# First attention layer: operands stored and staged in two groups of head pairs, the last x chunk loaded on two queues, the first feed-forward network paced

## The chip, the cores and the metric

The kernel runs on all eight NeuronCores of one Trainium2 chip (cores 0 to 3 are one die, 4 to 7 the other). Layer 0 is computed whole on every core; in layer 1 each core owns 256 of the 2,048 queries. The metric is the device time of the slowest core in microseconds (us). The profile is of one execution, on the slowest of its cores, which is core 6. Engines: PE (TensorE matmul), PEld (its weight loads), DVE (VectorE), ACT (ScalarE), POOL (GpSimd), SP (SyncE, which issues most DMAs).

## The reference

Only layer 0 is touched by the change. It is causal attention with 16 heads of 8 columns over 2,048 tokens of 128 columns, plus a feed-forward network ("the network" below) on the same normalised input:

```python
xn = layernorm(x)                                    # [2048, 128]
q, k, v = split(xn @ Wqkv + bqkv)                    # 16 heads, 8 columns each
s = einsum('bthd,bshd->bhts', q, k / sqrt(8)) + causal_mask
attn = einsum('bhts,bshd->bthd', softmax(s), v) @ Wout + bout
h = bitlinear(xn, w_fc) + gate * (xn @ v.T @ fast_b.T @ u.T)   # [2048, 512]
r = relu(h)
ffn = bitlinear(r * r, w_proj)                       # [2048, 128]
x = x + attn + ffn
...                                                  # layer 1: two more attentions and a mixture of experts
```

## The kernel before

**Front of layer 0** (`layer0_front`, lines 105 to 400). x comes in four chunks of 512 tokens, in the order `TOKENS = (3, 0, 1, 2)`, by `x_load`: places 0 and 2 on SP's queue, 1 and 3 on ACT's. DVE takes statistics and normalises, PE transposes into `cols` and projects. There are eight projected units u, listed in `PROJECTED`: q of chunk 3, then k of chunks 3, 0, 1, 2 (these five are the first `LATE`), then q of chunks 2, 1, 0. ACT moves each unit out of PSUM twice, DVE and ACT split it into three bf16 parts. SP then sends a unit through DRAM: `write` (three DMAs, line 94) stores the parts of all 128 rows, that is of all eight head pairs; `stage` (two DMAs, line 102) waits until its unit is stored and brings the rows back as 48-row operands into `qs` or `ks`. In SP's program a unit's stage stands behind the next unit's write. The last three units are split by DVE between units of the attention (`split_late`, `between={7, 14, 21}`).

**Attention** (`Plan`, lines 455 to 644, and `attention`, line 671). A job is (query chunk cq, quarter j of the heads); the chunks come in the order 3, 2, 1, 0 with j = 0 to 3 each, so there are 16 jobs. Job j of a chunk uses head pairs 2j and 2j + 1 alone. A job has
- "max" units: scores of one query tile against one key chunk (PE, L799, with the causal corner L809), reduced to row maxima by DVE (L996) straight from PSUM; two PSUM slots, so PE's unit u waits for DVE's unit u - 2. A job of chunk 3 has 30 of them, of chunk 2 22, of chunk 1 14, of chunk 0 6. The keys come in the order (cq, 0, 1, ...);
- a "turn", which sends the negative maxima through a small DMA into the operands (L815, L1021, L772), after which its scores can start;
- "scores": PE (L857), exponential by ACT (L928), four to a group of 128 keys, in a ring of three PSUM banks; a "product" (L879) for each group; then "move" (ACT, L949) and "norm" (PE, L820). After j = 3 a chunk also has "flip" (L825) and "proj" (L842, added to x by DVE at L1049).

The network has 32 units in a fixed order, for chunks 3, 2, 1, 0: four "up" (PE L890, ACT L938, POOL L972) and then four "down" (PE L896, ACT L943, POOL L978). They use the scores' ring of banks and the whole PE array. Ups need the special unit "fc" (ternary weights turned and combined, L829 to L830), downs need "pr" (L834).

**Order.** One planner (`merge`, line 476) writes a single order for PE ahead of time with its own clock model in ns; every engine runs its share of this order, in order. `arrives` gives the time at which it supposes that a q or k chunk is staged, or that "fc" and "pr" may run. While no job's scores can run yet, the planner puts a network unit wherever no max unit is due. Once scores can run, it takes one only where the chosen work lies more than `GAP` = 700 ns behind, and what is left of the network goes to the end. When the attention of layer 0 is over, all engines meet (line 757) before layer 1 starts (DVE L1109, line 1216 on SP).

Of the kernel before, what the change touches and what calls it, by code (L numbers as in the profile page):

```python
# [13 lines left out]
P = 128  # L14
# [3 lines left out]
H, D = 16, 8  # L18
HQ = 4
NQ = H // HQ  # L20

CH = 512
NC = S // CH
TC = CH // P
# [16 lines left out]
Q_RUNS = ((0, False, 3), (1, False, 2), (2, False, 1))  # L41
K_RUNS = ((0, True, 3), (0, True, 2), (0, True, 1))
# [46 lines left out]
def write_parts(sp, parts_dram, parts, runs, stored):  # L89

    place = 0
    for part, rising, count in runs:
        src = parts[:, part:part + count] if rising else parts[:, part:part + 1].to_broadcast([P, count, parts.shape[2]])
        sp.dma_start(parts_dram[:, place:place + count], src).then_inc(stored, 16)
        place += count

def stage_parts(sp, rows_of, parts_dram, chunk, staged):

    by_half = parts_dram.rearrange("(a b d) r t -> b (d r) a t", b=2, d=D)  # L100
    for half in range(2):
        sp.dma_start(rows_of(half, slice(64 * half, 64 * half + SCORE_ROWS), chunk), by_half[half]).then_inc(staged, 16)

def layer0_front(core, ps, c, x_chunks, first_weights, others, weights, qs, ks, rows_of, ones, wqkv, bias, bias_v, bout, w_fc,
# [7 lines left out]
    ident = c["ident"]  # L113
# [21 lines left out]
    stored = [core.sem(f"p0_stored{u}") for u in range(U)]  # L135
# [6 lines left out]
    def columns_of(n):  # L142
        return slice(n * CH, (n + 1) * CH)
# [4 lines left out]
    def x_load(queue, place):  # L148
        queue.dma_start(*x_chunks[TOKENS[place]]).then_inc(x_landed[TOKENS[place]], 16)

    def sync(sp):
        x_load(sp, 0)
        for dst, src in first_weights:
            sp.dma_start(dst, src).then_inc(first_landed, 16)
        x_load(sp, 2)
        for dst, src in weights:
            sp.dma_start(dst, src).then_inc(w_landed, 16)
        for dst, src in others:
            sp.dma_start(dst, src).then_inc(landed, 16)

        for half in range(2):
            sp.dma_start(ks[64 * half + SCORE_ROWS:64 * half + SCORE_ROWS + SHIFT_ROWS], ones).then_inc(ones_placed, 16)

        def write(u):
            y, n = PROJECTED[u]
            sp.wait_ge(split, u + 1)
            write_parts(sp, parts_dram[y, :, :, columns_of(n)], parts[:, u], K_RUNS if y else Q_RUNS, stored[u])

        def stage(u):
            y, n = PROJECTED[u]  # L170
            sp.wait_ge(stored[u], STORED)
            stage_parts(sp, rows_of[y], parts_dram[y, :, :, columns_of(n)], n, (k_staged if y else q_staged)[n])

        for u in range(LATE):
            write(u)
            if u:
                stage(u - 1)
        stage(LATE - 1)
        for u in range(LATE, U):
            write(u)  # L180
            stage(u)
        sp.wait_ge(ones_placed, 32)

    def scalar(act):
        x_load(act, 1)
# [214 lines left out]
    return programs, tern_made, biased, late, [(sem, STORED) for sem in stored]  # L400
# [57 lines left out]
class Plan:  # L458
# [17 lines left out]
    def merge(self):  # L476
# [105 lines left out]
        while s < len(groups) * SB or m < len(groups) or first or special or others or network:  # L582
# [9 lines left out]
            elif "others" in now and before != "scores":  # L592
                take = "others"
            elif "scores" in now and (before == "product" or before == "scores" and s % 2):
# [41 lines left out]
            else:  # L636
# [10 lines left out]
HALVES = 2  # L647

ORDER = (3, 2, 1, 0)
TOKENS = (3, 0, 1, 2)  # L650
PROJECTED = ((0, 3), (1, 3), (1, 0), (1, 1), (1, 2), (0, 2), (0, 1), (0, 0))
# [6 lines left out]
             {("q", 3): 0, ("k", 3): 3000, ("k", 0): 9000, ("k", 1): 15000, ("k", 2): 21000,  # L658
              ("q", 2): 35000, ("q", 1): 45000, ("q", 0): 55000, "fc": 8000, "pr": 16000},
# [11 lines left out]
def attention(nc, core, ps, tag, plan, c, qs, ks, values, masks, wo, base, out, q_staged, k_staged, probs, probs_free=(),  # L671
# [85 lines left out]
    with nc.Block() as block:  # L757
# [20 lines left out]
        def _(pe):  # L778
            q_here, k_here = set(), set()
# [3 lines left out]
            def unit(u):  # L783
# [914 lines left out]
def build(nc, a, out):  # L1698
    with ExitStack() as outer:
# [10 lines left out]
        q_staged = [[core.sem(f"q{y}_staged{n}") for n in range(NC if y == 0 else 1)] for y in range(2)]  # L1710
        k_staged = [[core.sem(f"k{y}_staged{n}") for n in range(NC)] for y in range(2)]

        def rows_in(q):
            return [lambda half, rows, n: q[rows, n], lambda half, rows, n: ks[rows, :, n * CH:(n + 1) * CH]]

        def full(sems):
            return [(sem, STAGED) for sem in sems]
# [10 lines left out]
        with ExitStack() as ctx0:  # L1728
# [26 lines left out]
                w_fc, w_proj, fbT, v, x, xn, cols, tern, m1, values, parts, parts_dram, q_staged[0], k_staged[0])  # L1755

            def next_layer_loads(sp):
# [6 lines left out]
                      wo, x, x, full(q_staged[0]), full(k_staged[0]), probs, parts_stored, next_layer_loads, before=front, base_ready=(biased, 1),  # L1764
# [4 lines left out]
        with ExitStack() as ctx1:  # L1769
# [19 lines left out]
            with ExitStack() as early:  # L1789
# [17 lines left out]
                    by_token, pick, blocks, heads, ident, x, x_own, values, parts_dram, q_parts_dram, q_staged[1], k_staged[1])  # L1807
# [3 lines left out]
                          wo, norms.xn_own, hid_own, full(q_staged[1]), full(k_staged[1]), probs1, more_loads=router_loads,  # L1811
# [76 lines left out]
```

## Time and profile before

| | |
|---|---|
| time, median of 3 runs | 688.76 us (686.47 to 689.08) |
| the profiled execution | 687.06 us |
| span of its slowest core, 6 | 685.2 us (spans of the eight: 672.0 to 685.2) |
| granted clock, mean of core 6 | 0.900 (of the eight: 0.900 to 0.924) |
| PE busy | 596.9 us, 87% |
| DVE busy | 506.6 us, 74% |
| ACT busy | 403.0 us, 59% |
| POOL busy | 122.3 us, 18% |

The shares are means over stages with different limits, so the rows below go by stage: the front and layer 0's first job (0 to about 90 us), the later jobs (90 to 474), the end of layer 0 (474 to 485.6) and layer 1 (from 485.6), which the change leaves alone.

### The profile page before, as it was taken

To read this page: it belongs to the slowest core of one execution; us is meant where nothing else is said; L and a number is where in the kernel's file an instruction comes from. 1 tells how busy PE (TensorE), PEld (TensorE's weight loads), DVE (VectorE), ACT (ScalarE), POOL (GpSimd) and SP (SyncE) were. 2 spreads that over 40 slices of the span, in tenths; PEclk is the share of its full clock that TensorE was granted. 3 is DMA by queue.
4 is the path that set the end of the run, shared out by engine and by line. 5 is a ranking of instruction groups with operands and counts; after the bars stand their busy time and mean duration, and the time that the engine had idled before them with its cause. 6 is when DMAs were issued, how large, how long until landed. Compare 5 with 4: busy or idle time off the path is not lost. (4 is left out here: it accounts for less than half of the span.)

```text
span 685.2 us, 12665 instructions; the slowest of 8 cores (672.0 to 685.2 us)
## 1 busy us (share of the span) xinstructions
PE 596.9 (87%) x4978; PEld 260.6 (38%) x4978; DVE 506.6 (74%) x780; ACT 403.0 (59%) x911; POOL 122.3 (18%) x167
## 2 busy tenths in 40 slices
PE   4679889999999999999999999989775249999698
PEld 1424432323222333232333344424644004456497
DVE  5778799899999988988888888551485267991254
ACT  3512158788877877888887787554135004665342
POOL 3764220101010011010011112243553000000000
PEclk9968799999999999999999999956998556999699
DMA  5995700000000000000000000000559950000000
GB/s 134 263 238 119 148 1 1 2 1 1 1 2 1 1 1 2 1 2 2 2 1 1 2 3 2 2 1 0 174 115 226 273 128 2 2 4 2 1 1 9
DMA packets 35540, 32.11 MB, mean 47 GB/s; under 512 B 7156, under 2 KB 33924, under 8 KB 35220
## 3 DMA queue, kind: packets, MB, share of 16 engines
q1 hardware_dynamic: 31560, 26.05, 15.8%
q10 hardware_dynamic: 3920, 5.24, 2.6%
q8 instruction: 40, 0.66, 0.4%
q14 instruction: 20, 0.16, 0.1%
HBM read 21.17 MB, written 9.96 MB: 45 GB/s over the span
## 5 line engine op out<-in xcount | busy, mean ns | idle before, releaser
L996 DVE TENSOR_REDUCE a_part_max<-psum 128x2 f32<-128x1024 f32 (+3 forms) x336 | 379.2, 1170 | 60.7 <-PE psum L809 36.6
L928 ACT ACTIVATE a_probs<-psum 128x512 f32<-128x512 f32 (+8 forms) x768 | 335.1, 521 | 137.2 <-PE psum L857 73.9
L879 PE MATMUL psum<-a_probs,values 128*9 128x512 f32 (+15 forms) x1792 | 180.9, 479 | 2.1 <-POOL a_probs L960 1.7
L857 PE MATMUL psum<-qs,ks 50*128 50x512 bf16 (+3 forms) x640 | 166.6, 362 | 6.4 <-ACT a_probs L928 3.8
L799 PE MATMUL psum<-ks,qs 48*128 48x512 bf16 (+3 forms) x640 | 135.8, 359 | 10.6 <-DVE a_part_max L996 6.4
L857 PEld LDWEIGHTS psum<-qs,ks 50*128 50x128 bf16 x640 | 45.8, 94 | 159.3 <-ACT a_probs L928 139.3
L960 POOL TENSOR_SCALAR_AFFINE_SELECT a_probs<-a_probs 128x512 f32<-128x512 f32 x64 | 40.8, 638 | 330.1 <-ACT a_probs L928 329.7
L799 PEld LDWEIGHTS psum<-ks,qs 48*128 48x128 bf16 x640 | 35.6, 94 | 52.7 <-DVE a_part_max L996 32.4
L879 PEld LDWEIGHTS psum<-a_probs,values 128*9 128x9 f32 x1792 | 27.4, 89 | 56.6 <-issue 40.5
L799 PE MATMUL psum<-ks,qs_own 48*128 48x512 bf16 x96 | 24.2, 472 | 27.8 <-issue 15.6
L809 PE MATMUL psum<-future,rows 64*128 64x128 bf16 (+2 forms) x384 | 36.2, 218 | 0.0
L1025 DVE RECIPROCAL a_rden<-psum 128x16 f32<-128x16 f32 (+1 forms) x20 | 4.9, 247 | 37.2 <-PE psum L820 37.1
L809 PEld LDWEIGHTS psum<-future,rows 64*128 64x128 bf16 x384 | 25.6, 96 | 8.3 <-issue 0.5
L938 ACT ACTIVATE hidden<-psum 128x512 f32<-128x512 f32 x16 | 9.6, 597 | 29.6 <-PE psum L890 29.6
L857 PE MATMUL psum<-qs_own,ks 50*128 50x256 bf16 (+15 forms) x256 | 25.7, 235 | 0.0
L820 PEld LDWEIGHTS psum<-ident,a_ctx_rows 128*128 128x128 f32 x144 | 19.7, 210 | 12.4 <-DVE a_part_max L996 8.0
L820 PE MATMUL psum<-ident,a_ctx_rows 128*128 128x36 f32 x144 | 21.7, 298 | 1.4 <-ACT a_ctx_rows L949 1.1
L890 PE MATMUL psum<-cols,fcT 128*128 128x512 f32 x32 | 22.6, 796 | 0.0
L943 ACT COPY a_down_out<-psum 128x128 f32<-128x128 f32 x16 | 4.2, 265 | 30.1 <-PE psum L896 30.1
L896 PE MATMUL psum<-projT,hidden 128*128 128x128 f32 x128 | 21.0, 319 | 1.0 <-DVE x L1049 0.8
L1622 ACT ACTIVATE moe_silu<-psum 128x256 f32<-128x256 f32 x24 | 9.0, 383 | 20.1 <-PE psum L1603 14.3
L1627 POOL TENSOR_SCALAR n_var<-n_var 128x2 f32<-128x2 f32 x1 | 0.2, 219 | 115.0 <-DVE n_var L1672 115.0
(206 smaller groups left out, 561.9 us busy)
## 6 DMA issues: line engine op xcount, KB each, us to landing
ks<-parts SPq DMA_DIRECT2D x16, 384.0 KB, 8.1
parts<-a_probs SPq DMA_DIRECT2D x8, 384.0 KB, 3.1
qs<-parts SPq DMA_DIRECT2D x8, 384.0 KB, 6.1
parts<-a_probs SPq DMA_DIRECT2D x8, 256.0 KB, 3.6
gates<-in_tables SPq DMA_DIRECT2D x1, 2048.0 KB, 9.7
parts<-parts SPq DMA_DIRECT2D x4, 384.0 KB, 5.5
gates<-in_wg ACTq DMA_DIRECT2D x1, 1536.0 KB, 12.5
ups<-in_wu ACTq DMA_DIRECT2D x1, 1536.0 KB, 18.5
```

Of the source, the lines that this page charges most:

```text
L799: ins = pe.matmul(ps[:, bank + half, m * w:(m + 1) * w], qs[rows(half, False), cq, 2 * j + pr, i * P:(i + 1) * P], ks[rows(half, False), 2 ...
L809: ins = pe.matmul(ps[:, bank + half, 0:len(prs) * w].rearrange("p (m w) -> p m w", w=w)[:, :, masked + after:], c["rows64"][these, part], ...
L820: ins = pe.matmul(ps[:, bank, i * HR:(i + 1) * HR], ctx_rows[:, n % 2, i * P:(i + 1) * P], heads_of_rows, start=True, stop=True)
L857: ins = pe.matmul(bank[:, m, skip:W], ks[rows(half, True), 2 * j + pr, t * P:(t + 1) * P], qs[rows(half, True), cq, 2 * j + pr, skip:W], s ...
L879: ins = pe.matmul(ps[32 * g:32 * g + D + 1, O0, skip:W], values[:, t, HQ * j + g, :], probs[:, k % RING, g % 2, g // 2, skip:W], start=(t ...
L890: ins = pe.matmul(ps[:, bank_of(b), :], fcT[:, what * P:(what + 1) * P], cols[:, n * CH:(n + 1) * CH], start=True, stop=True)
L896: ins = pe.matmul(ps[:, bank_of(b), 0:P], relu[:, g, what * P:(what + 1) * P], projT[:, g, :], start=(g == 0), stop=(g == G - 1))
L928: act.activation(probs[:, k % RING, half, prs[0]:prs[-1] + 1, skip:W], ps[:, bank_of(b), :].rearrange("p (h q) -> p h q", h=HB)[:, :, skip:W],
L938: act.activation(relu[:, g, :], ps[:, bank_of(e), :], ACT.Relu).then_inc(exped, 1)
L960: pool.affine_select(out=corner, in_=corner, compare_op=ALU.is_ge, fill=0.0, base=0, pattern=[[0, 2], [0, 2], [1, masked]], channel_multip ...
L996: dve.tensor_reduce(part_max[live, b, :, kc].rearrange("p (h m i) -> p h m i", h=2, m=2)[:, :, prs[0]:prs[-1] + 1, i], ps[live, bank:bank ...
L1622: act.activation(silu[:, u % G, :], ps[:, u % G, 0:OWN], ACT.Silu).then_inc(silued, 1)
```

## The change

1. A unit is stored and staged in two groups, `PAIRS`: pairs 0 and 1 (32 rows, a quarter of the bytes), and pairs 2 to 7 (96 rows). Each group has semaphores of its own, and a max unit waits only for the group of its job. SP's order is rewritten: the first groups of q and k of chunk 3 go first, the second groups trail by two units.
2. The first x chunk to be used (place 0, token chunk 3, the last of x) is loaded in halves, one on SP's queue and one on ACT's.
3. The planner's due times change, and a rule, `PACE`, lets it take a network unit right behind a max unit while the network's share lies behind the scores' share.

```diff
+EVERY_PAIR = slice(0, H // 2)
-def write_parts(sp, parts_dram, parts, runs, stored):
+def write_parts(sp, parts_dram, parts, runs, stored, pairs=EVERY_PAIR):
-    place = 0
+    place, rows = 0, slice(2 * D * pairs.start, 2 * D * pairs.stop)
...
+        sp.dma_start(parts_dram[rows, place:place + count], src).then_inc(stored, 16)
...
-        sp.dma_start(rows_of(half, slice(64 * half, 64 * half + SCORE_ROWS), chunk), by_half[half]).then_inc(staged, 16)
+        sp.dma_start(rows_of(half, slice(64 * half, 64 * half + SCORE_ROWS), chunk, pairs), by_half[half][:, pairs]
+                     ).then_inc(staged, 16)
...
-        x_load(sp, 0)
+        x_load(sp, 0, slice(0, TC // 2))
...
-        for u in range(LATE):
-            write(u)
-            if u:
-                stage(u - 1)
-        stage(LATE - 1)
+        write(0, 0)
+        write(1, 0)
+        stage(0, 0)
+        stage(1, 0)
+        for u in range(2, LATE):
+            write(u, 0)
+            write(u - 2, 1)
+            stage(u, 0)
+            stage(u - 2, 1)
+        for u in range(LATE - 2, LATE):
+            write(u, 1)
+            stage(u, 1)
         for u in range(LATE, U):
-            write(u)
-            stage(u)
+            for part in range(2):
+                write(u, part)
+            for part in range(2):
+                stage(u, part)
         sp.wait_ge(ones_placed, 32)
 
     def scalar(act):
+        x_load(act, 0, slice(TC // 2, TC))
         x_load(act, 1)
         x_load(act, 3)
...
-            dve.wait_ge(x_landed[n], 16)
+            dve.wait_ge(x_landed[n], 16 if place else 32)
...
+            elif "network" in now and before == "max" and (len(self.network) - len(network)) * PACE * len(groups) * SB < len(self.network) * s:
+                take = "network"
             elif "scores" in now and (before == "product" or before == "scores" and s % 2):
                 take = "scores"
...
+PACE = 0.6
+PAIRS = (slice(0, 2), slice(2, H // 2))
...
-             {("q", 3): 0, ("k", 3): 3000, ("k", 0): 9000, ("k", 1): 15000, ("k", 2): 21000,
-              ("q", 2): 35000, ("q", 1): 45000, ("q", 0): 55000, "fc": 8000, "pr": 16000},
+             {("q", 3): 0, ("k", 3): 3000, ("k", 0): 6000, ("k", 1): 9000, ("k", 2): 13000,
+              ("q", 2): 35000, ("q", 1): 45000, ("q", 0): 55000, "fc": 16000, "pr": 24000},
...
-                    if cq not in q_here:
-                        pe.wait_ge(*q_staged[cq])
-                        q_here.add(cq)
-                    if kc not in k_here:
-                        pe.wait_ge(*k_staged[kc])
-                        k_here.add(kc)
+                    for here, staged in ((q_here, q_staged[j][cq]), (k_here, k_staged[j][kc])):
+                        if staged not in here:
+                            pe.wait_ge(*staged)
+                            here.append(staged)
```

## Rows read from the trace of the kernel before

**Rows 1.** Windows of core 6: length, busy us (instructions) by engine, PEclk, DMA share, GB/s.

```profile
35.76:88.52 52.76, 44.96 (x186) 20.69 (x181) 42.36 (x42) 8.97 (x20) 25.15 (x24) 0.74 0.71 155
46.00:55.00 9.00, 9.00 (x14) 2.38 (x15) 6.80 (x8) 1.79 (x3) 3.11 (x3) 0.51 0.75 162
100.00:205.00 105.00, 103.18 (x814) 28.84 (x809) 99.69 (x102) 86.67 (x183) 7.68 (x12) 1.00 0.01 1
205.00:331.00 126.00, 122.38 (x986) 38.82 (x982) 111.41 (x121) 102.66 (x220) 10.19 (x16) 0.97 0.01 2
443.00:474.00 31.00, 28.21 (x157) 8.23 (x156) 10.29 (x52) 16.21 (x45) 11.21 (x18) 0.52 0.00 1
```

**Rows 2.** Timeline of core 6's front: start, length, work, [idle before, releaser].

```profile
4.98 0.87 DVE L284 BATCH_NORM_STATS2 n_st<-x 128x6 f32<-128x128 f32 x4 [4.98 <-DMA x<-in_x]
...
35.27 0.29 PE L799 MATMUL psum<-ks,qs 48*128 48x128 bf16 x4 [1.40 <-ACT a_probs L195]
```

**Rows 3.** Timeline of core 5, PE, the first max unit.

```profile
33.80 0.29 PE L799 MATMUL psum<-ks,qs 48*128 48x128 bf16 x4 [2.00 <-DMA ks<-parts]
```

**Rows 4.** Timeline of core 6 in the first job: fc, an up, max units behind ups.

```profile
43.76 0.69 DVE L1034 COPY fcT<-psum 128x512 f32<-128x512 f32 x1 [2.08 <-PE psum L830]
...
50.92 2.07 PE L890 MATMUL psum<-cols,fcT 128*128 128x512 f32 x2
...
53.58 1.23 DVE L996 TENSOR_REDUCE a_part_max<-psum 128x2 f32<-128x1024 f32 x1 [1.32 <-PE psum L799]
...
85.81 1.23 DVE L996 TENSOR_REDUCE a_part_max<-psum 128x2 f32<-128x1024 f32 x1 [0.15 <-PE psum L799]
```

**Rows 5.** Timeline of core 6: job 4's turn on DVE, job 3's move on ACT.

```profile
231.01 0.21 DVE L1021 COPY a_max_rows<-psum 32x128 bf16<-32x128 bf16 x1 [0.36 <-PE psum L815]
...
249.63 0.65 ACT L949 COPY a_ctx_rows<-psum 128x512 f32<-128x512 f32 x1
```

**Rows 6.** Waits of core 6, 205 to 331 us: total, times, longest.

```profile
ACT a_probs L928 <- PE psum L857: 22.9, 46, 1.7
...
PE psum L857 <- ACT a_probs L928: 1.7, 8, 0.3
```

**Rows 7.** Timeline of core 6 at the end of layer 0.

```profile
463.74 1.89 PE L820 MATMUL psum<-ident,a_ctx_rows 128*128 128x36 f32 x8
...
470.68 2.07 PE L890 MATMUL psum<-cols,fcT 128*128 128x512 f32 x2
...
475.33 0.98 PE L820 MATMUL psum<-ident,a_ctx_rows 128*128 128x36 f32 x8
...
479.75 0.69 DVE L1049 TENSOR_TENSOR x<-psum,x 128x512 f32<-128x512 f32 x1 [1.31 <-PE psum L842]
...
484.65 0.45 POOL L978 TENSOR_TENSOR x<-a_down_out,x 128x128 f32<-128x128 f32 x1 [0.44 <-ACT a_down_out L943]
```

**Rows 8.** Timeline of core 6, SP: the three stores of one unit.

```profile
60.64 1.57 SPq L94 DMA_DIRECT2D parts<-a_probs  x3
```

**Rows 9.** Timeline of core 6, PE: products with a flip, a proj and neither between.

```profile
253.16 1.04 PE L879 MATMUL psum<-a_probs,values 128*9 128x512 f32 x8
254.13 0.66 PE L825 MATMUL psum<-ident,a_ctx_tok 128*128 128x128 f32 x4
...
255.47 1.05 PE L879 MATMUL psum<-a_probs,values 128*9 128x512 f32 x8
256.45 1.16 PE L842 MATMUL psum<-wo,a_ctx_cols 128*128 128x128 f32 x8
...
258.29 1.04 PE L879 MATMUL psum<-a_probs,values 128*9 128x512 f32 x8
...
260.24 1.05 PE L879 MATMUL psum<-a_probs,values 128*9 128x512 f32 x8
```

**Rows 10.** Timeline of core 6: a down among max units, the last down's copy.

```profile
426.49 1.16 PE L896 MATMUL psum<-projT,hidden 128*128 128x128 f32 x8
...
430.68 0.27 ACT L943 COPY a_down_out<-psum 128x128 f32<-128x128 f32 x1 [1.23 <-PE psum L896]
```

More of the change, by code:

```diff
@@ L86, in dram, with stage_parts @@
         return self.nc.dram_tensor(name, shape, dt, kind="Internal").ap()
-def write_parts(sp, parts_dram, parts, runs, stored):
-    place = 0
+EVERY_PAIR = slice(0, H // 2)
+def write_parts(sp, parts_dram, parts, runs, stored, pairs=EVERY_PAIR):
+    place, rows = 0, slice(2 * D * pairs.start, 2 * D * pairs.stop)
     for part, rising, count in runs:
-        src = parts[:, part:part + count] if rising else parts[:, part:part + 1].to_broadcast([P, count, parts.shape[2]])
-        sp.dma_start(parts_dram[:, place:place + count], src).then_inc(stored, 16)
+        src = (parts[rows, part:part + count] if rising else
+               parts[rows, part:part + 1].to_broadcast([rows.stop - rows.start, count, parts.shape[2]]))
+        sp.dma_start(parts_dram[rows, place:place + count], src).then_inc(stored, 16)
         place += count
-def stage_parts(sp, rows_of, parts_dram, chunk, staged):
+def stage_parts(sp, rows_of, parts_dram, chunk, staged, pairs=EVERY_PAIR):
     by_half = parts_dram.rearrange("(a b d) r t -> b (d r) a t", b=2, d=D)
     for half in range(2):
-        sp.dma_start(rows_of(half, slice(64 * half, 64 * half + SCORE_ROWS), chunk), by_half[half]).then_inc(staged, 16)
+        sp.dma_start(rows_of(half, slice(64 * half, 64 * half + SCORE_ROWS), chunk, pairs), by_half[half][:, pairs]
+                     ).then_inc(staged, 16)
 def layer0_front(core, ps, c, x_chunks, first_weights, others, weights, qs, ks, rows_of, ones, wqkv, bias, bias_v, bout, w_fc,
@@ L134, in layer0_front @@
         core.sem(f"p0_{n}") for n in ("mm", "moved", "high", "rested", "middle", "v_ready", "v_moved", "kb", "split"))
-    stored = [core.sem(f"p0_stored{u}") for u in range(U)]
+    stored = [[core.sem(f"p0_stored{u}_{part}") for part in range(2)] for u in range(U)]
     w = [w_fc[:], w_proj[:].rearrange("p (g d) -> p g d", g=G)]
@@ L399, in layer0_front @@
     late = [split_late(u) for u in range(LATE, U)]
-    return programs, tern_made, biased, late, [(sem, STORED) for sem in stored]
+    return programs, tern_made, biased, late, [(sem, STORED) for both in stored for sem in both]
 SRING, RING = 3, 4
@@ L778, in _ @@
         def _(pe):
-            q_here, k_here = set(), set()
+            q_here, k_here = [], []
             if before:
@@ L1709, in build, with full @@
         q_parts_dram = core.dram("q_parts", (P, PRODUCTS, OWN), BF16)
-        q_staged = [[core.sem(f"q{y}_staged{n}") for n in range(NC if y == 0 else 1)] for y in range(2)]
-        k_staged = [[core.sem(f"k{y}_staged{n}") for n in range(NC)] for y in range(2)]
+        q_staged, k_staged = ([[core.sem(f"{what}0_staged{n}_{part}") for part in range(2)] for n in range(NC)] for what in "qk")
+        q1_staged, k1_staged = [core.sem("q1_staged")], [core.sem(f"k1_staged{n}") for n in range(NC)]
         def rows_in(q):
-            return [lambda half, rows, n: q[rows, n], lambda half, rows, n: ks[rows, :, n * CH:(n + 1) * CH]]
-        def full(sems):
-            return [(sem, STAGED) for sem in sems]
+            return [lambda half, rows, n, pairs: q[rows, n, pairs],
+                    lambda half, rows, n, pairs: ks[rows, pairs, n * CH:(n + 1) * CH]]
+        def full(sems, j):
+            return [(sem[min(j, 1)] if j is not None else sem, STAGED) for sem in sems]
         def tokens(ap):
@@ L1763, in build @@
                       (lambda these, part, i, kc, w: c["future"][these, part], None),
-                      wo, x, x, full(q_staged[0]), full(k_staged[0]), probs, parts_stored, next_layer_loads, before=front, base_ready=(biased, 1),
+                      wo, x, x, [full(q_staged, j) for j in range(NQ)], [full(k_staged, j) for j in range(NQ)], probs, parts_stored, next_layer_loads, before=front, base_ready=(biased, 1),
                       network=(cols, fcT, projT, hidden, tern, m1, uT, gate, tern_made), aside=norms.early(),
```

21 lines of the change are left out of this document (11 added, 10 removed).

## The prediction

> **What bounds the kernel now.** I read the windows by stage first, then the waits of each stage, then timelines where a wait began or ended.
>
> The first job has no scores to overlap with. Between its first and its last maxima lie 52.76 us, of which DVE works 42.36 [rows 1]; the other 10.4 us are waits for PE. Most of them come from the network units that PE runs between max units. At 1.2 GHz an up takes 2.07 us, and the max unit behind it reaches DVE 1.32 us late; at 2.4 GHz it is late by only 0.15 [rows 4]. The mean granted clock was 0.74 there [rows 1]. The unit "fc" costs DVE 2.08 us of waiting [rows 4].
>
> The first max unit started when ACT had moved the last projected unit, not when a DMA landed [rows 2]. On core 5 it did wait for the staged keys, 2.00 us [rows 3]. Core 6, the slowest, is the one that counts.
>
> From 100 to 205 us DVE is the bound, 99.69 of 105 us, and PE is nearly as full [rows 1]. From 205 us on the bound is PE. Job 4's turn was made at 231.01, but the scores of job 3 held PE and ACT until 249.63, so the maxima were 18.6 us ahead [rows 5]. ACT waited 22.9 us for PE's scores between 205 and 331, and PE only 1.7 us for ACT [rows 6]. What is added to PE there moves the end of the layer.
>
> The end is a tail. The last four ups run among the last job's steps, and the last four downs after its "proj": DVE adds proj by 480.44, and POOL's last addition ends at 485.10 [rows 7]. Only then can the engines meet and start layer 1.
>
> **The change part by part**, against the profiled execution, 687.06 us; the median shown is 1.70 us above it.
>
> *Stores and stages in two groups.* The same bytes go out in twice the DMAs: ten for a unit instead of five, so 25 more on SP for the five early units. Three stores take SP 1.57 us [rows 8], or 0.53 each, so 13 us more of issuing, between about 16 and 60 us. Behind them on SP stand only later stages, whose users come much later: second groups are for job 1, after 88 us, and q of chunk 2 for job 4. The first groups are a quarter of the bytes and go ahead. On core 6 this gives nothing, because ACT releases the first unit [rows 2]; if that cover were gone, the gain would be core 5's 2.00 us [rows 3], which is the other bound. I take 0.
>
> *x in halves.* The front starts on the first chunk, at 4.98 us [rows 2], and everything up to the first max unit hangs on it. The halves can save between nothing and the 0.87 us that its four statistics take [rows 2], since the second chunk must then be there too; ACT's own chunk is issued one DMA, about 0.5 us, later. I take -0.4. The Trainium skill, "DMA: Bandwidth & Descriptors", section "Issuing engines are not separate DMA queues", says that DMAs of all queues share the same 16 engines and that a second queue saves issue time only; by that rule this term is nearer 0 and the sum below 0.4 higher.
>
> *Due times.* The planner counts 1,131 ns for a full max unit (64 + 1,024/0.96). The six units of key chunk 3 run from 3,000 to about 9,400 of its time, so at 16,000 seven of key chunk 0 are out: "fc" comes after 13 max units instead of after 6. Followed on, four ups come after it, then "pr", four downs, four ups, and four downs and two ups around the turn. That makes 18 network units before the first score, where the same rules gave 21.
> In time: DVE's work stays 42.4 us. Its waits become 2.1 for fc; about 3 for four ups at 1.2 GHz (of 4 x 1.32, since the second late split, some 1.9 us of DVE, falls on the first two); about 1 for pr; 8 x 0.15 for the rest at 2.4 GHz. That is 7.3 instead of 10.4, so -3.1; one down now stands ahead of the turn at 2.4 GHz and gives back some 0.5. I take -2.5. Bounds: at 2.4 GHz throughout, 10.4 - 0.5 - 13 x 0.15 = 8 saved; with all twelve at 1.2 GHz the waits are 12 x 1.32 + 3.1 = 18.9, so 8.5 lost.
>
> *Pacing.* There are 160 groups, 640 scores, 32 network units; the rule takes the unit after d are done when s > 12d. With 18 done nothing happens until s = 217, in job 3 (s = 192 to 255, about 206 to 250 us). The other 14 then follow one to every three groups up to s = 373, in job 6. So 14 units, six ups and eight downs, go into the stretch in which PE is the bound, and none into 100 to 205.
> The price of one: a product followed by a proj of 1.16 us comes 2.82 us before the next product, one without comes 1.95 before (three scores and one max unit in both), so 0.87; a flip of 0.66 us makes 2.31, so 0.36 [rows 9]. A down takes 1.16 us [rows 10], like the proj. I take 0.87 for a down and 0.77 for an up at 2.4 GHz, by its length: 8 x 0.87 + 6 x 0.77 = 11.6. The bounds are 14 x 0.36 = 5.0 and 14 x 1.16 = 16.2, the whole operation without overlap. ACT and POOL do the same steps as before; ACT has room there (102.66 of 126 us [rows 1]), and what is queued behind a network exponent is a score's, which lies in the price.
> Taken away: three downs among job 13's maxima at 426 to 431 us, after the last of which ACT had waited 1.23 us [rows 10]. By the price above -2.6 (0 to -3.7, three times 1.23).
> At the end, the 4.66 us after proj (485.10 - 480.44) go, and the four ups no longer stand ahead of product, norm, flip and proj. The clock was 0.52 from 443 to 474 [rows 1] and rose just behind those ups: the norm took 1.89 us before and 0.98 after [rows 7]. Without them norm, flip and proj may run at 1.2 GHz, 0.91 + 0.66 + 1.16 = 2.7 us more [rows 7, 9]; what the ups held up there, at most part of one 2.07, comes back. I take the two as nearly even: -4.7 (-3.7 to -6.2).
>
> *Sum:* 0 - 0.4 - 2.5 + 11.6 - 2.6 - 4.7 = +1.4 us, so 688.5 for an execution like the profiled one, and 690.2 against the median.
>
> **Rivals.** About 0.5%, 3.4 us, is what a measurement of this kernel can tell from no change.
>
> A, the forecast: the gains of the first job and the end pay for the paced units; within 0.5%, 687 to 692. Chance 0.37.
>
> B, slower: PE has no slack at all from 205 us on, and a paced unit costs its 1.16 us, 16.2 in all, with the end at 1.2 GHz (-3.7) and the downs worth 2: 0 - 0.4 - 2.5 + 16.2 - 2 - 3.7 = +7.6, so 696. It decides from about 1.0 us a unit. For it: PE's 1.7 us of waiting [rows 6]. Against it: the proj and flip intervals. Chance 0.33.
>
> C, faster: the units are mostly absorbed at the flip's 0.36, 5.0 in all: 0 - 0.4 - 2.5 + 5.0 - 2.6 - 5.5 = -6.0, so 683. For it: ACT's 22.9 us of waiting show that PE's order is not tight. Against: that time is PE's own work. Chance 0.15.
>
> D, faster by the clock in the first job: it stays at 2.4 GHz through the ups, and 8 us are saved instead of 2.5: -4.1, so 685. The Trainium skill, "TensorE: Matmul & The Clock Gate", section "Part 1: The HAM clock gate", has it that the slow clock is the resting state and steady work releases it. By that the dense run from fc on would lift it early. Against it: between 46 and 55 us PE was busy for all 9.00 us at a clock of 0.51 [rows 1]. Chance 0.15, of which I leave 0.03 to "same".
>
> E, the change does nothing that matters: the staging is hidden and the pace rule seldom finds a max unit ahead of a free bank, so units fall to the end again; 688 to 689. Its chance lies in A.
>
> **The numbers.** Predicted 690.2. A range from 681 (C and D in part together) to 698 (B, a little beyond) leaves out 2 in 10; A's own is 687 to 692. Faster 0.27, same 0.40, slower 0.33.
>
> **What would show it.** In the profile after: the first max unit at 34 to 35.3 us on core 6, released by ACT; fc behind 13 max units; job 0's turn some 3 us earlier, with the first-job clock near 0.7; ups and downs (L938, L943) spread over 206 to 330 us, 14 of them; job 6's move some 10 us later relative to job 0's turn; nothing of the network after the last proj, and layer 1 within 0.6 us of it. I am wrong if PE's order in the paced stretch is shorter or longer for a unit than 0.4 or 1.1 us, if the units run before 205 us, or if the first job ends more than 6 us earlier or 3 us later than before.

## The result and the profile after

The changed kernel takes 696.55 us (median of 8 executions, 691.04 to 736.09); the kernel before, run beside it, 688.35 (683.00 to 689.78). Three of the eight ran with the clock of a die lowered and are left out of the ratio: 1.0104, 95% interval 1.0054 to 1.0155. The change makes the kernel 1.0% slower, 7.2 us. The forecast was 690.2 in a range of 681 to 698; "within 0.5%" was its likeliest case, and it did not come.

The profiled execution took 699.38 us. Its slowest core, 6, is a poor witness: its second layer, which the change leaves alone, took 211.8 us there against 189 to 202 on the others. So I compare moments that all cores have, as means over the eight cores (start of the named instruction, for the last proj its end, in us from the start of the span; the kernels behind the second are the experiments below):

| kernel | turn of job 0 | move of job 0 | move of job 3 | move of job 7 | last proj done | layer 1 starts |
|---|---|---|---|---|---|---|
| before | 89.0 | 130.8 | 247.7 | 354.8 | 475.6 | 480.8 |
| after | 84.3 | 133.8 | 252.6 | 370.4 | 488.8 | 489.3 |
| e1, staging only | 87.6 | 132.6 | 249.7 | 357.2 | 478.6 | 483.8 |
| e2, planner only | 84.8 | 128.8 | 247.8 | 365.7 | 482.2 | 482.7 |
| e10, late stages after the turn | 84.5 | 128.0 | 247.1 | 365.0 | 481.7 | 482.2 |
| e11, e10 with early pace | 84.7 | 127.8 | 251.9 | 359.4 | 474.8 | 475.3 |
| before, 16 units (e5) | 86.5 | 130.5 | 248.2 | 355.4 | 472.3 | 472.8 |
| after, 16 units (e4) | 84.5 | 134.4 | 248.0 | 357.1 | 472.0 | 472.6 |
| due times, 16 units (e12) | 84.6 | 127.2 | 241.3 | 350.4 | 467.8 | 468.3 |

From before to after, stage by stage: -4.7 us up to job 0's turn, +7.7 from there to job 0's move, +1.9 to job 3's, +10.7 to job 7's, -7.1 to the start of layer 1; +8.5 in all. The +7.7 is the stage that nothing in the prediction speaks of.

Core 6's windows after, against [rows 1] (the first job, the stretch in which DVE is the bound, the paced stretch). The columns are the stretch and its length, then busy us of PE, PEld, DVE, ACT and POOL with their instructions, the granted clock, the DMA share and GB/s:

```profile
35.76:88.52 52.76, 39.40 (x217) 17.75 (x216) 47.14 (x51) 6.91 (x16) 21.82 (x21) 0.77 0.81 190
100.00:205.00 105.00, 101.40 (x799) 29.34 (x792) 99.12 (x101) 86.48 (x183) 9.28 (x14) 1.00 0.01 1
205.00:331.00 126.00, 124.02 (x1014) 42.50 (x1009) 110.70 (x118) 100.52 (x212) 18.62 (x28) 1.00 0.01 1
```

DVE is fuller in the first job (47.14 of 52.76 in place of 42.36). From 205 to 331 us PE is at 124.02 in place of 122.38, and at a granted clock of 1.00 in place of 0.97: more work got through there, and the moves still came later.

Core 6's front and first turn, against [rows 2, 4] (timeline: start, length, work, [idle before, releaser]):

```profile
3.56 0.87 DVE L300 BATCH_NORM_STATS2 n_st<-x 128x6 f32<-128x128 f32 x4 [3.56 <-DMA x<-in_x]
...
35.66 0.29 PE L817 MATMUL psum<-ks,qs 48*128 48x128 bf16 x4 [1.40 <-issue]
...
54.54 0.69 DVE L1052 COPY fcT<-psum 128x512 f32<-128x512 f32 x1 [2.07 <-PE psum L848]
...
83.77 0.21 DVE L1039 COPY a_max_rows<-psum 32x128 bf16<-32x128 bf16 x1 [0.49 <-PE psum L833]
...
88.10 0.60 PE L875 MATMUL psum<-qs,ks 50*128 50x512 bf16 x3 [1.21 <-DMA qs<-a_max_rows]
```

x lands 1.42 us earlier, the first max unit starts 0.39 later, fc comes 10.8 us later, the turn 6.7 us earlier (90.51 before).

The same turn on core 5, an ordinary core: SP's queue, then PE and DVE, then windows.

```profile
59.11 0.80 SPq L106 DMA_DIRECT2D ks<-parts  x2
59.95 3.44 SPq L98 DMA_DIRECT2D parts<-a_probs  x6
65.38 2.71 SPq L106 DMA_DIRECT2D qs<-parts  x4
68.14 2.88 SPq L98 DMA_DIRECT2D parts<-a_probs  x6
74.20 1.86 SPq L106 DMA_DIRECT2D qs<-parts  x4
76.11 2.88 SPq L98 DMA_DIRECT2D parts<-a_probs  x6
82.67 2.07 SPq L106 DMA_DIRECT2D qs<-parts  x4
...
85.75 0.43 SPq L1779 DMA_DIRECT2D wf<-in_softmax_weights  x1
86.22 1.44 SPq L792 DMA_DIRECT2D qs<-a_max_rows  x2
```

```profile
83.71 0.21 DVE L1039 COPY a_max_rows<-psum 32x128 bf16<-32x128 bf16 x1 [0.49 <-PE psum L833]
...
93.22 3.64 DVE L1014 TENSOR_REDUCE a_part_max<-psum 128x2 f32<-128x1024 f32 x3 [4.92 <-PE psum L827]
...
91.55 1.03 PE L875 MATMUL psum<-qs,ks 50*128 50x512 bf16 x3 [4.72 <-DMA qs<-a_max_rows]
...
88.00:91.50 3.50, 0.00 (x0) 0.00 (x0) 0.30 (x1) 0.00 (x0) 0.00 (x0) 0.65 0.72 156
91.50:100.00 8.50, 8.45 (x42) 2.05 (x42) 5.21 (x5) 6.09 (x12) 0.00 (x0) 0.54 0.00 0
```

DVE has the maxima's rows ready at 83.92. Their two DMAs, 4 KB each, can be issued only at 86.22, because SP is still staging the last late q unit and then issues three loads for the next layer; and they land behind those transfers. PE stands still for 4.72 us; from 88 to 91.5 us the DMA engines move 156 GB/s. It comes back at half clock: for the next 8.5 us PE is busy 8.45 of them at a granted 0.54. Before, PE waited at most 0.4 us at this place. After, the cores 0 to 7 wait 8.4, 5.5, 4.8, 4.4, 5.5, 4.7, 1.2 and 5.0 us, 4.9 on the mean. I call this the hold. Core 6, with 1.2 us of it, starts layer 1 at 485.81, 0.18 us behind its own time before (485.63).

The paced stretch and the end on core 6, against [rows 6, 7] (waits: total, times, longest; then the timeline):

```profile
ACT a_probs L946 <- PE psum L875: 18.3, 42, 1.1
PE psum L875 <- ACT a_probs L946: 0.7, 3, 0.3
```

```profile
477.87 1.90 PE L838 MATMUL psum<-ident,a_ctx_rows 128*128 128x36 f32 x8 [0.79 <-ACT a_ctx_rows L967]
...
482.49 2.04 PE L860 MATMUL psum<-wo,a_ctx_cols 128*128 128x128 f32 x8 [0.88 <-DVE a_ctx_cols L1050]
...
484.57 0.69 DVE L1067 TENSOR_TENSOR x<-psum,x 128x512 f32<-128x512 f32 x1 [2.23 <-PE psum L860]
...
485.81 0.87 DVE L1127 BATCH_NORM_STATS2 n_st<-x 128x6 f32<-128x128 f32 x4 [0.54 <-PEq L777]
```

Sixteen network units, eight ups and eight downs, now run between 201.8 and 321.9 us on core 6. Nothing of the network stands after the last proj: layer 1 starts 0.55 us behind it. The last norm and proj do run at 1.2 GHz (1.90 and 2.04 us).

### The profile page after: what moved, and what is told of

Read it like the earlier page. It is cut to its first block and busy times, and to the rows that moved or that the text cites. A ratio compares the mean times of both kernels' runs of the same rounds, so it can differ in the third digit from the quotient of the medians.

```text
span 697.6 us, 12717 instructions; the slowest of 8 cores (677.9 to 697.6 us)
## 1 busy us (share of the span) xinstructions
PE 606.1 (87%) x4978; PEld 263.5 (38%) x4978; DVE 507.5 (73%) x780; ACT 404.7 (58%) x911; POOL 122.3 (18%) x167
## 5 line engine op out<-in xcount | busy, mean ns | idle before, releaser
L897 PE MATMUL psum<-a_probs,values 128*9 128x512 f32 (+15 forms) x1792 | 185.0, 489 | 1.6 <-ACT a_probs L946 1.2
L875 PE MATMUL psum<-qs,ks 50*128 50x512 bf16 (+3 forms) x640 | 160.6, 361 | 7.6 <-ACT a_probs L946 3.7
L817 PE MATMUL psum<-ks,qs 48*128 48x512 bf16 (+3 forms) x640 | 130.7, 360 | 14.5 <-DVE a_part_max L1014 10.3
L875 PEld LDWEIGHTS psum<-qs,ks 50*128 50x128 bf16 x640 | 43.9, 94 | 161.0 <-ACT a_probs L946 138.9
L897 PEld LDWEIGHTS psum<-a_probs,values 128*9 128x9 f32 x1792 | 27.1, 89 | 58.2 <-issue 40.5
L827 PE MATMUL psum<-future,rows 64*128 64x128 bf16 (+2 forms) x384 | 34.0, 218 | 0.0
L990 POOL TENSOR_TENSOR hidden<-hidden 128x512 f32<-128x512 f32 x16 | 16.6, 1040 | 64.6 <-ACT hidden L956 64.6
L875 PE MATMUL psum<-qs_own,ks 50*128 50x160 bf16 (+15 forms) x256 | 26.8, 253 | 0.0
L1680 DVE TENSOR_TENSOR moe_hidden<-psum,moe_silu 128x256 f32<-128x256 f32 x24 | 10.0, 424 | 14.4 <-ACT moe_silu L1640 14.4
L908 PE MATMUL psum<-cols,fcT 128*128 128x512 f32 x32 | 20.2, 717 | 0.0
## 6 DMA issues: line engine op xcount, KB each, us to landing
gates<-in_tables SPq DMA_DIRECT2D x1, 2048.0 KB, 10.7
```

Of the source, the lines that this page charges most:

```text
L817: ins = pe.matmul(ps[:, bank + half, m * w:(m + 1) * w], qs[rows(half, False), cq, 2 * j + pr, i * P:(i + 1) * P], ks[rows(half, False), 2 ...
L827: ins = pe.matmul(ps[:, bank + half, 0:len(prs) * w].rearrange("p (m w) -> p m w", w=w)[:, :, masked + after:], c["rows64"][these, part], ...
L875: ins = pe.matmul(bank[:, m, skip:W], ks[rows(half, True), 2 * j + pr, t * P:(t + 1) * P], qs[rows(half, True), cq, 2 * j + pr, skip:W], s ...
L897: ins = pe.matmul(ps[32 * g:32 * g + D + 1, O0, skip:W], values[:, t, HQ * j + g, :], probs[:, k % RING, g % 2, g // 2, skip:W], start=(t ...
L908: ins = pe.matmul(ps[:, bank_of(b), :], fcT[:, what * P:(what + 1) * P], cols[:, n * CH:(n + 1) * CH], start=True, stop=True)
L990: pool.tensor_tensor(relu[:, g, :], relu[:, g, :], relu[:, g, :], ALU.mult).then_inc(squared, 1)
```

## The experiments

The theory after the result: the loss has two parts, the hold, and paced units that cost more than they save elsewhere. The rivals: the planner alone is the whole loss, or the staging alone. All ratios are to the kernel before in the same call, with 95% intervals; 0.01 is 6.9 us. "L..." in the fences are lines of each kernel's own text; the diffs are shortened.

**e1, the staging and the x halves alone.**

```
-  ("k", 0): 6000, ("k", 1): 9000, ("k", 2): 13000, ... "fc": 16000, "pr": 24000
+  ("k", 0): 9000, ("k", 1): 15000, ("k", 2): 21000, ... "fc": 8000, "pr": 16000
-  elif "network" in now and before == "max" and (...) * PACE * ...: take = "network"
```

> The changed kernel with the due times of before and without the pacing: only the storing and staging in two groups of pairs and the halved first x chunk are left of the change. Theory of the plan (the loss comes from the sixteen paced network units): 0 to -1 us against before, ratio 0.998 to 1.001, first job's turn at 88 to 90 us on the mean of the cores as before. Rival, the staging is the cost (each unit of late q work takes twice the DMA issues, and the turn's small DMA stands behind them): +4 to +5 us, ratio about 1.007, with 4 us or more of PE wait for qs just after the first turn.

1.0012 (0.9983 to 1.0041). The staging alone costs nothing measurable. SP is late here too (its last late stage is issued at 78.8 us on core 5), but the turn comes at 87.6 and mostly finds the queue empty; the mean wait for qs is 1.7 us, and 5.3 on core 1.

**e2, the planner alone.** Staging and x loads of before, due times and pacing of after.

> The kernel before with only the changed planner: due times of the first job's units and the paced network; staging and x loads as before. Theory that the loss has two parts (paced units at some +12 to +14 us against gains of 12 us in the first job, the bank of downs and the tail; and 4 us from the turn's DMA held on SP by the staging): the hold is gone, the paced price stays, so +2 to +4 us, ratio 1.003 to 1.006, PE wait for qs after the first turn under 1.5 us. Rival, the plan alone is the whole loss: +6 us or more, ratio 1.009 or above.

0.9970 (0.9933 to 1.0007): level with before, or a little faster. Both of the expectation's ratios missed: the planner is not the loss, and the whole change lies 1.0104 - 0.9970 = 0.0134 (+-0.0063) above it, 9 us, more than the mean wait of the hold; e10 shows below that this is the hold. No core waits for qs. SP on core 5, with first score:

```profile
46.71 1.57 SPq L94 DMA_DIRECT2D parts<-a_probs  x3
...
71.15 1.57 SPq L94 DMA_DIRECT2D parts<-a_probs  x3
75.50 0.83 SPq L102 DMA_DIRECT2D qs<-parts  x2
...
77.36 0.43 SPq L1763 DMA_DIRECT2D wf<-in_softmax_weights  x1
85.24 1.44 SPq L775 DMA_DIRECT2D qs<-a_max_rows  x2
...
87.95 0.59 PE L860 MATMUL psum<-qs,ks 50*128 50x512 bf16 x3
```

With the staging of before SP starts the first late store at 46.71 us; after the change at 59.95. It has been idle for 7 us when the turn comes. So neither half is slow by itself: the staging makes SP 8 to 9 us later, the planner makes the turn 4 us earlier, and only together do they meet.

**e3, the turn's two DMAs of job 0 on ACT's queue.**

```
+  elif kind == "unit" and units[e] == ("turn", 0, None):
+      act.wait_ge(unit_used, e + 1)
+      for half in range(2): act.dma_start(qs[...], max_rows[...]).then_inc(max_loaded[0], 16)
```

> The changed kernel with the two small DMAs of job 0's turn issued by ACT, which has nothing to do there, in place of SP, whose queue is still staging. Theory that the hold on SP costs the whole kernel its 4.7 us: PE's wait for qs after the first turn falls from 4.7 to below 2.5 us and the time by 3 to 4.5 us against the changed kernel, ratio to before about 1.004 to 1.006. Rival, the hold lies beside work that has to be done anyway (DVE and the late units catch up in it): the wait shrinks, the milestone of the second job's end does not move by more than 1 us, ratio 1.009 to 1.011. Second rival, the hold is in the rings of the DMA engines and not in SP's queue: the wait stays above 4 us.

1.0046 (1.0015 to 1.0078), 0.0058 (+-0.0060) under the changed kernel, 4 us, at the edge of what the runs can tell. The wait falls from 4.9 to 3.4 us on the mean: it is below 1 us on two cores, and 4.9, 6.8 and 4.2 us on three. Core 5:

```profile
83.77 2.09 SPq L106 DMA_DIRECT2D qs<-parts  x4
...
84.86 1.80 ACTq L941 DMA_DIRECT2D qs<-a_max_rows  x2
...
91.97 1.03 PE L877 MATMUL psum<-qs,ks 50*128 50x512 bf16 x3 [4.24 <-DMA qs<-a_max_rows]
...
88.00:92.00 4.00, 0.03 (x2) 0.03 (x4) 1.20 (x2) 0.00 (x0) 0.00 (x0) 0.71 0.84 209
```

Issued at once, the two DMAs still take 5.3 us from the end of the issue to PE's start, and 209 GB/s go past from 88 to 92 us. So the time came out in the theory's band and the wait between theory and second rival: only three cores stay above the rival's 4 us. Both SP's order and the transfers already under way hold the turn; how the loss divides between them is not shown. The Trainium skill, "DMA: Bandwidth & Descriptors", section "Issuing engines are not separate DMA queues", says that DMAs started by several engines share the same 16 DMA engines; the trace agrees, with 4.24 us of wait in place of 4.72 on this core.

**e4 and e5, the network cut to its first 16 units,** in the changed kernel and in the kernel before. The network of token chunks 1 and 0 is left out, and the end of layer 0 waits only for the downs that are left.

```
-  for n in ORDER
+  for n in ORDER[:2]
```

> The changed kernel with the network of only the first two chunks of tokens (3 and 2): 16 of 32 units; the output lacks the network of chunks 1 and 0. All 16 run before the first score, so the sixteen paced units are absent and all else of the change stands. The difference to the changed kernel is the price of the sixteen in the paced stretch: at 0.85 us each 13.6 us (time about 683, ratio to before 0.991), at 1.16 us 18.6 us (678, 0.984), at 0.36 us 5.8 us (691, 1.003).

0.9836 (0.9787 to 0.9884): the sixteen paced units cost 0.0268 (+-0.0071), 18.4 us or 1.15 us each, in the kernel as changed.

> The kernel before with the network of only the first two chunks of tokens: 16 of 32 units; the output lacks the network of chunks 1 and 0. What goes is 4 units of the first job, 4 downs between there and 431 us, and 8 units of the tail. Theory that a unit costs PE's own time wherever it is put (the paced sixteen cost 1.15 us each, 18.4 us together, and the changed planner alone comes out level with before): 16 to 19 us less than before, ratio 0.972 to 0.977, and so 0.7 to 1.2 per cent faster than the changed kernel without its paced units. Rival, the old places were cheap (0.85 us a unit or less, as the account of the prediction had it with -9.8 us for the units taken away): 8 to 13 us less, ratio 0.981 to 0.988.

0.9863 (0.9821 to 0.9904): the same sixteen cost 9.4 us in their old places (five in the first job, three at 426 us, eight in the tail), 0.59 each. The theory, that a unit costs the same wherever it stands, is refuted; the rival, the prediction's own account of the units taken away (-9.8), is right.

**e12, the due times alone,** with the staging of before and the same 16 units.

> The staging and x loads of before, the due times of the change, and the network of only the first two chunks (16 of 32 units; the output lacks the network of chunks 1 and 0): no hold, no paced units, the due times alone. It differs from the changed kernel without its paced units by the staging and x loads only, and from the kernel before without the same units by the due times only. Theory that the hold costs its 7 us with or without paced units, and that the due times are worth as much: ratio 0.973 to 0.978 (0.9836 and 0.9863 for the two others), the turn of job 0 at 84 to 85 us and the start of the second layer 6 to 8 us earlier than in both. Rival, without paced units the scores catch up what the hold cost before job 3 ends: ratio 0.982 to 0.987, level with both.

0.9763 (0.9730 to 0.9796) and the turn at 84.6 us, as the theory had it; layer 1 starts 4.5 us earlier than in e5 and 4.2 earlier than in e4, less than its 6 to 8. Against e5 the due times are worth 0.0100 (+-0.0053), 6.9 us; against e4 the hold costs 0.0073 (+-0.0059), 5 us, without any paced unit. And without a hold the sixteen paced units cost 0.9970 - 0.9763 = 0.0207 (+-0.0050), 14.3 us, 0.89 each. The gain of the due times is only partly the first job: by the table e12 leads e5 by 1.9 us at job 0's turn, 3.3 at its move, 6.9 at job 3's move and 5.0 at job 7's. So the lead is made before about 245 us. Core 5's windows from 84 to 100 us and from 205 to 331 us, e5 and then e12:

```profile
84.00:100.00 16.00, 11.59 (x74) 3.86 (x78) 12.36 (x16) 5.47 (x11) 0.00 (x0) 0.61 0.03 12
205.00:331.00 126.00, 122.03 (x993) 38.70 (x989) 109.39 (x121) 99.62 (x214) 10.83 (x17) 0.96 0.01 2
```

```profile
84.00:100.00 16.00, 15.12 (x117) 4.78 (x113) 15.40 (x14) 12.06 (x24) 0.68 (x2) 1.00 0.01 2
205.00:331.00 126.00, 123.03 (x1011) 38.02 (x1011) 112.89 (x121) 105.31 (x225) 10.19 (x16) 1.00 0.01 2
```

Around the turn e5 runs at a granted clock of 0.61 and e12 at 1.00; from 205 us on it is 0.96 against 1.00 (0.98 against 1.00 on the mean of the cores). But e12 has a dip of its own where e5 has none: 0.96 against 1.00 from 130 to 205 us, on the mean. The dips have moved more than they have gone. Why they fall where they do was not tried, and what each is worth of the 6.9 us is not shown.

**e6, the changed kernel with a pace of 0.25,** so that the sixteen run before 205 us.

```
-  PACE = 0.6
+  PACE = 0.25
```

> The changed kernel with a pace of 0.25 in place of 0.6: the sixteen units fall at s = 84 to 160, in the stretch from 100 to 205 us in which DVE is busy 95% of the time and ends the waits. Theory that PE is as full as DVE there (3.8 to 4.0 of every 4 us): the price stays 1.0 to 1.2 us a unit, the turn of job 3 comes 10 us or more later than in the changed kernel and what follows earlier by the same, ratio to before 1.008 to 1.013. Rival, the units are hidden behind DVE there: 8 us or more less than the changed kernel, ratio 0.998 or below.

0.9978 (0.9944 to 1.0011), 0.0126 (+-0.0061) below the changed kernel, although the hold is still in (5.1 us on the mean). The rival is right: over e4 the sixteen cost 0.0142, 9.8 us, 0.61 each, in place of 18.4. DVE's stretch hides about half of a unit. That DVE is the bound there can be read from the waits of core 6 before, 100 to 205 us (total, times, longest):

```profile
PEld psum L799 <- DVE a_part_max L996: 14.1, 33, 0.6
DVE a_part_max L996 <- PE psum L809: 1.7, 5, 0.5
```

PE's weight loads wait for DVE there and DVE hardly for PE. From 205 to 331 us the same loads wait 5.4 us for DVE, and DVE 10.1 us for PE.

**e7, pacing late,** the kernel before with the pace rule at 0.95.

> The kernel before, its staging and due times kept, with the pacing alone at 0.95: 21 units early as before, the other eleven at s = 401 to 576, so that the tail after the last projection is empty. Theory that a unit costs PE 1.15 us among the scores: the eight of the tail, which cost 4.65 us there (0.58 each), cost 9.2 us now, so +3 to +5 us against before, ratio 1.005 to 1.008. Rival, ACT is the bound of these late jobs and hides them: -3 to -4.7 us, ratio 0.993 to 0.996.

1.0052 (1.0025 to 1.0079), +3.6 us, as the theory had it. Layer 1 starts 0.5 us behind the last proj in place of 5.2, and the scores end later by more than that.

**e8, the late q units stored and staged whole.**

```
-  for part in range(2): write(u, part)
-  for part in range(2): stage(u, part)
+  write_parts(sp, ..., stored[u][0])        # all pairs
+  stage_parts(sp, ..., q_staged[n][0])      # all pairs
```

> The changed kernel with the three late q units stored and staged whole, as before: three stores and two stages a unit on SP in place of six and four; the two groups of pairs stay for the first five units. Theory that SP's doubled issues for the late units make the backlog in which the turn's DMA and its ring wait (SP ends its staging at 86.2 us of core 5 now, at 77.8 with the staging of before): SP is through before the first turn at 84 us on most cores, PE's wait for qs there falls from 5 to below 1.5 us, and the time by 5 to 7 us against the changed kernel, ratio to before 0.996 to 1.002. Rival, the backlog comes from the five early units alone (SP starts the first late store at 60 us in place of 47): the wait stays above 3 us and the ratio above 1.005.

1.0122 (1.0077 to 1.0167); the wait is 7.0 us on the mean. My theory falls, the rival is right. Half the issues do not make SP faster here (core 5):

```profile
61.27 1.93 SPq L98 DMA_DIRECT2D parts<-a_probs  x3
67.79 0.83 SPq L106 DMA_DIRECT2D qs<-parts  x2
68.67 1.96 SPq L98 DMA_DIRECT2D parts<-a_probs  x3
78.31 1.92 SPq L106 DMA_DIRECT2D qs<-parts  x2
80.27 1.99 SPq L98 DMA_DIRECT2D parts<-a_probs  x3
87.59 0.83 SPq L106 DMA_DIRECT2D qs<-parts  x2
```

A late unit takes 7 to 12 us, of which SP issues for 3 to 4: each stage waits for its own store to land (4.6 to 7.7 us here), and the next store stands behind that stage. The backlog is already there at 61.27, from the five early units in two groups.

**e10, the late stages after the first turn.** Stores stay in place; stages and the next layer's loads move behind the turn's two DMAs.

```
   for u in range(LATE, U):
       for part in range(2): write(u, part)
-      for part in range(2): stage(u, part)
...
   sp.dma_start(qs[...], max_rows[...]).then_inc(max_loaded[n % 2], 16)
+  if n == 0: stage_late(sp); more_loads(sp)
```

> The changed kernel with the stages of the three late q units, and the three loads for the next layer behind them, issued after the first turn's two DMAs in place of before them; the late stores stay where they are (q of the other chunks is first needed by job 4's maxima, after 200 us). Theory that the turn's DMA waits behind these bulk transfers, in SP's order and in the rings: PE's wait for qs after the first turn falls from 5 to below 1 us on all cores, there is no drop of the clock behind it, the first score comes 4 us or more earlier, and the ratio to before is 0.994 to 1.001, that of the planner alone or below. Rival, the stores of the late units are enough for the hold: the wait stays above 2.5 us and the ratio above 1.004.

0.9968 (0.9934 to 1.0002), as expected: the planner's own level, 0.0136 (+-0.0061) below the changed kernel. No core waits for qs. Core 5:

```profile
62.11 10.85 SPq L98 DMA_DIRECT2D parts<-a_probs  x18
83.73 1.43 SPq L798 DMA_DIRECT2D qs<-a_max_rows  x2
85.21 5.78 SPq L106 DMA_DIRECT2D qs<-parts  x12
...
86.44 0.59 PE L884 MATMUL psum<-qs,ks 50*128 50x512 bf16 x3
...
88.00:100.00 12.00, 11.65 (x80) 2.76 (x80) 11.86 (x12) 10.66 (x23) 0.00 (x0) 1.00 1.10 179
```

The same bulk transfers now run at 179 GB/s under the scores, with PE busy 11.65 of 12 us at full clock (cores 3 and 6 still have a stretch at half clock behind the turn; from 88 to 100 us the mean of the cores is 0.93, in place of 0.62 in the changed kernel). Their volume costs nothing measurable; their place ahead of two small DMAs cost 9 us. Whether the late stages or the next layer's loads do the holding was not separated: e10 moves both.

**e9 and e11, the early pace without the hold:** e2 and e10 with PACE = 0.25.

> The staging and x loads of before with the changed planner and a pace of 0.25: neither the hold of the first turn's DMA nor paced units in a stretch where PE is the bound. Theory that the two costs are separate and add: the planner with a pace of 0.6 is at 0.997 of before, and the pace of 0.25 took 1.26 per cent off the changed kernel, so ratio 0.983 to 0.988 (675 to 679 us), job 3's turn some 9 us later than with the pace of 0.6 and the start of the second layer 7 us earlier. Rival, the early pace only used the time that the hold had left DVE and the banks to catch up in: ratio 0.993 or above.

0.9889 (0.9850 to 0.9929): a little above the expected band, whose upper end lies inside the interval, and below the rival's 0.993. Over e12 the sixteen early units cost 8.7 us, 0.54 each.

> The same with a pace of 0.25: the whole change, with its staging in two groups, its halved x chunk and its planner, but for the place of the late stages and for the pace. Theory that both repairs add: ratio 0.981 to 0.988. If the staging in two groups is worth something once its stall is gone, it lies 2 us or more below the same planner with the staging of before; if it is worth nothing, within 1.5 us of it. Rival, the repaired staging collides elsewhere: 0.990 or above.

0.9879 (0.9840 to 0.9919), 680.62 us beside 689.62 for the kernel before: the best version here, 1.2% under before and 2.2% under the changed kernel. It lies 0.001 from e9, so the staging in two groups and the x halves are worth nothing measurable even without the hold. Core 5 from 130 to 205 and from 205 to 331 us, e10 and then e11:

```profile
130.00:205.00 75.00, 72.58 (x569) 20.79 (x569) 71.85 (x72) 62.31 (x131) 7.17 (x10) 1.00 0.01 1
205.00:331.00 126.00, 124.12 (x1009) 42.48 (x1013) 110.72 (x119) 99.70 (x212) 18.78 (x28) 1.00 0.01 1
```

```profile
130.00:205.00 75.00, 74.86 (x550) 24.66 (x548) 64.06 (x65) 60.88 (x124) 14.59 (x21) 1.00 0.00 1
205.00:331.00 126.00, 122.93 (x1046) 40.12 (x1042) 112.36 (x121) 104.93 (x230) 12.59 (x20) 1.00 0.01 2
```

Moved ahead, the units fill PE (72.58 to 74.86 of 75) and delay DVE's maxima (71.85 to 64.06), and the later stretch gets through more scores (ACT 99.70 to 104.93).

## Why the prediction was right and wrong

The runs split the change as follows. The due times give -6.9 us (e12 to e5), the units taken from their old places -9.4 (e5), the paced sixteen +14.3 (e2 to e12): together -2, the planner alone. The hold adds +9.2 (after to e2), the staging and the halves nothing besides (e10 to e2). The sum is +7, the result; it closes by itself, since each term is the difference of two neighbouring runs, so it tells sizes and tests nothing. And the -6.9 was measured without the sixteen: e5's half clock behind the turn (0.60 from 88 to 100 us, mean of the cores) is something that the kernel before hardly has (0.94), so in the full kernel the due times may be worth less.

*The staging at 0: wrong, and the step that decided.* SP did fall behind: the first late store went from 46.7 to 59.9 us on core 5. But its issuing for the early units grew by about 9 us (24 us in place of 15) and not by 13; that of the late units, which grew by 6 (13.5 in place of 7.7), was not in the sum; and SP waited 20.1 us for its own stores to land, in place of 13.8 (40 to 95 us). Before, it also had 15.1 us of waiting for DVE's splits in hand; after, 0.3. "Behind them on SP stand only later stages, whose users come much later" was false. Behind them stands the first turn's DMA, whose user comes at once, and I moved that turn ahead myself in another term. The bounds of this term held only a gain. Each half alone costs nothing measurable (e1, e2); the sum of terms had no place for their meeting, which cost 9 us.

*x in halves, -0.4:* nothing measurable. x landed 1.42 us earlier on core 6 and the first max unit did not follow.

*The first job, -2.5: too small.* I followed the order to 18 network units before the first score; it is 16, fifteen of them ahead of the turn, where twenty stood before. The mean turn came 4.7 us earlier, and the due times gave a gain behind it that I had no term for (e12 to e5: 1.9 us at the turn, 6.9 at job 3's move). With the units taken from the first job it is about -9 for my -2.5.

*The price of a paced unit, 0.87 and 0.77: right where nothing else holds the kernel.* e2 against e12 gives 0.89 each (0.67 to 1.10). There are sixteen and not fourteen, so 14.3 us for my 11.6. In the changed kernel itself it is 1.15 (0.85 to 1.46), rival B's price; the intervals overlap, and whether the hold makes the units dearer stays open.

*The downs at 426 us, -2.6, and the end, -4.7:* together -7.3; the stage from job 7's move to layer 1 is shorter by 7.1, and by 8.9 in e2. The end at 1.2 GHz came as forecast.

*The rivals.* B's side came true, slower by 1.0%, but by the hold, a place that none of the rivals named. C was refuted (0.89 a unit, not 0.36), and D too: the first two ups still came at 1.2 GHz, 2.08 us each on core 6, at a first-job clock of 0.77 in place of 0.74. E failed as well, since the pace rule did place its units. Without the hold, A would have been right: e2 and e10 are at 0.997. The range held the time because B had been priced, not because its cause had been seen. That the forecast missed by only some 6 us is also luck: the first job was undersized by about 6.5 us, and the hold (9.2) and the paced units (2.7) were missed the other way.

*Its own signs of being wrong.* Three were just passed: the turn came 6.7 us earlier on core 6 (limit 6; 4.7 on the mean), the first paced unit ran at 201.8 us (limit 205), and a unit cost 1.15 us in the changed kernel (limit 1.1). None of them points at SP's queue.

*Open:* why the clock's dips move with the due times; why the ratio puts the hold at 9 us (+-4.3). The table accounts for most of it by the wait alone: against e2 and e10 the changed kernel's first score (92.4 us, mean of the cores) comes 4.6 and 5.0 us later, job 7's move 4.7 and 5.4, the start of layer 1 6.6 and 7.1. Where the last 2 us arise is not shown. The half clock behind the hold costs little: from the first score to job 0's move the changed kernel takes 41.5 us on the mean, e2 41.0 and e10 40.5.

## What to carry to other kernels

When one part of a change delays a queue and another brings forward something that uses the queue, price the meeting: list every DMA that stands behind the added ones, the small ones first, with its new due time. Put bulk transfers that nobody needs soon behind a small urgent one, not ahead; issuing the small one from another engine gave back only part (4 of 9 us, +-4). Put filler work for a full engine into the stretch where another engine is the bound (0.54 to 0.61 us a unit there, 0.89 or more where PE itself is), and read a stretch's bound from what ends its waits, not from busy time alone: PE was 97 and 98.5% busy in the two (e10, core 5).

## What the runs showed of the hardware

- The turn's two DMAs of 4 KB, issued on an idle queue, were used by PE 2.6 us after their issue began (89.15 to 91.74, before, core 5, where PE waited 0.38 us for them). Behind four bulk stages and three loads on their own queue it was 5.3 us (86.22 to 91.55, after, core 5), and 7.1 us when they were issued 1 us behind four bulk stages on another engine's queue (84.86 to 91.97, e3, core 5).
- PE stood still for 4.72 us and came back at a granted clock of 0.54 for 8.5 us, though it was busy for 8.45 of them (after, core 5). The Trainium skill, "TensorE: Matmul & The Clock Gate", section "Part 1: The HAM clock gate", has the slow clock as the resting state, which activity releases; the trace agrees: the clock was down while PE stood still (0.65 from 88 to 91.5 us) and is at 1.00 from 100 to 104.
- DMA traffic of 179 GB/s under the scores left PE and DVE at 11.65 and 11.86 of 12 us (88 to 100 us, e10, core 5); in e2, without that traffic, they were at 11.61 and 11.94.
